# One pool of seven PSUM banks and explicit places for value units and jobs in a two-branch attention kernel

**Profile.** One profiled execution on the slowest core, in us unless ns is written; L12 is line 12 of the kernel. 1 busy time (PEld: TensorE's weight loads), 2 busy tenths in 40 slices (PEclk: granted clock), 3 DMA queues, 4 the chain that ended last, 5 costly groups with the idle time before them and its releaser, 6 DMA issues.

```text
span 666.6 us, 11655 instructions
## 1 busy us (share of the span) xinstructions
PE 623.5 (94%) x4222; PEld 289.1 (43%) x4222; DVE 378.0 (57%) x1094; ACT 463.4 (70%) x531; POOL 105.9 (16%) x257
## 2 busy tenths in 40 slices
PE   6879889999999999999999999999999899999996
PEld 5655333333333333333333333343333456565564
DVE  6798876476455636646564673655552366533433
ACT  1458767888898788889878888988988634422221
POOL 4486002102100310210021021022001310000000
PEclk8989999999999999999999999999999999999999
DMA  3003214113031220407223040221000000000000
GB/s 89 1 0 49 33 19 64 24 27 55 12 49 22 45 39 11 65 4 188 34 35 49 3 64 13 37 44 24 1 3 1 1 0 1 17 0 17 2 16 16
DMA packets 17527, 19.52 MB, mean 29 GB/s; under 512 B 6720, under 2 KB 14144, under 8 KB 17472
## 3 DMA queue, kind: packets, MB, share of 16 engines
q1 hardware_dynamic: 15072, 18.50, 15.6%
q10 hardware_dynamic: 2400, 0.30, 0.3%
HBM read 3.84 MB, written 1.05 MB: 7 GB/s over the span
## 4 chain that ended last, share of the span: by engine, by line
PE 75%; ACT 12%; DVE 8%; issue 3%; DMA 1%; SPq 0%; POOL 0%; ACTq 0%; DVEq 0%; POOLq 0%
PE ps L1354 26%; PE ps L1335 20%; ACT probs L726 10%; PE ps L1440 7%; PE ps L1425 5%; PE ps L1426 5%; PE ps L1265 4%; PE ps L1302 3%; PE ps L1288 1%; PE ps L1284 1%; DVE probs L1201 1%; DVE xn L825 1%; DVE masked_scores L887 1%; PE ps L1236 1%; DMA x_tok<-in_x 1%
## 5 line engine op out<-in xcount | busy, mean ns | idle before, releaser
L726 ACT ACTIVATE probs<-ps 128x1024 f32<-128x1024 f32 (+2 forms) x416 | 391.9, 991 | 74.0 <-PE ps L1335 71.9
L887 DVE CUSTOM_DVE_ANT_0 masked_scores<-ps,mask_q 128x384 bf16<-128x384 f32 (+3 forms) x256 | 111.7, 488 | 66.9 <-PE ps L1265 65.6
L1354 PE MATMUL ps<-probs,v_cos_pad 128*32 128x512 f32 x1024 | 136.4, 605 | 0.0
L1335 PE MATMUL ps<-q_cos_t,k_cos_t 64*128 64x512 f32 x512 | 122.7, 477 | 4.7 <-ACT probs L726 4.4
L601 POOL TENSOR_SCALAR_AFFINE_SELECT probs<-probs 128x512 f32<-128x512 f32 x64 | 40.4, 637 | 402.2 <-ACT probs L726 402.2
L1335 PEld LDWEIGHTS ps<-q_cos_t,k_cos_t 64*128 64x128 f32 x512 | 47.8, 183 | 122.8 <-ACT probs L726 84.0
L891 DVE TENSOR_REDUCE neg_piece<-ps 128x1 f32<-128x512 f32 x128 | 82.4, 686 | 31.6 <-PE ps L1265 31.0
L1335 PE MATMUL ps<-q_causal_t,k_causal_t 64*128 64x512 f32 (+3 forms) x384 | 72.5, 415 | 13.5 <-ACT probs L726 12.8
L775 ACT ACTIVATE probs<-ps 128x512 f32<-128x512 f32 x48 | 28.5, 596 | 79.3 <-PE ps L1426 71.7
L1354 PE MATMUL ps<-probs,v_causal_pad 128*32 128x512 f32 (+3 forms) x768 | 78.5, 496 | 0.3 <-POOL probs L601 0.3
L1335 PEld LDWEIGHTS ps<-q_causal_t,k_causal_t 64*128 64x128 f32 x384 | 32.9, 183 | 91.2 <-ACT probs L726 66.2
(11 more groups left out here) (153 smaller groups left out, 459.9 us busy)
## 6 DMA issues: line engine op xcount, KB each, us to landing
q_causal_t<-parts_t_rope SPq DMA_DIRECT2D x64, 64.0 KB
q_cos_t<-parts_t_cos SPq DMA_DIRECT2D x56, 64.0 KB
k_cos_t<-parts_t_cos SPq DMA_DIRECT2D x28, 64.0 KB
k_cos_t<-parts_t_cos SPq DMA_DIRECT2D x56, 32.0 KB
parts_cos<-in_w SPq DMA_DIRECT2D x2, 768.0 KB, 5.5
x_tok<-in_x SPq DMA_DIRECT2D x4, 256.0 KB, 4.4
k_causal_t<-parts_t_rope SPq DMA_DIRECT2D x16, 64.0 KB
k_causal_t<-parts_t_rope SPq DMA_DIRECT2D x32, 32.0 KB
```

The source lines that it names most:

```text
L726: act.activation(step_probs(n), step_scores(n), ACT.Exp).then_inc(probs_ready, 1)
L887: ins = dve.tensor_tensor_reduce(out=masked_scores[:, head % 2, at:at + keys], in0=scores, in1=mask_q[:, BANK - keys:BANK], scale=-1.0, sc ...
L1335: ins = pe.matmul(slot(n)[:, i, at:at + width], rounded(keys[:, j * P:(j + 1) * P]), rounded(queries[:, q0:q0 + width]), start=True, stop= ...
L1354: ins = pe.matmul(acc[32 * h:32 * h + 32, lo:], v, unit_probs(n)[:, h, lo:], start=j == 0, stop=True, skip_group_check=True)
```

**Starting point.**

- three runs, us: 668.32, 671.62, 673.11 (median 671.62)
- profiled execution: span, us: 666.6
- TensorE (PE) busy: 623.5 us, 94%
- ScalarE (ACT) busy: 463.4 us, 70%
- VectorE (DVE) busy: 378.0 us, 57%
- chain that ended last: PE 75%, ACT 12%, DVE 8%, issue 3%
- exponentials (L726): 391.9 us busy, 74.0 us idle before them, 71.9 of it for scores (L1335)

**Computes.**

```python
xn = layernorm(x)
# branch 1: cosine attention, 16 heads of 8
q, k = l2norm(heads(xn @ Wq.T)), l2norm(heads(xn @ Wk.T))
a1 = softmax(g_scale * q @ k.T) @ heads(xn @ Wv.T)
# branch 2: rotary causal attention (16 query heads, 4 key heads), then a mixture of 4 experts, top 2
y  = xn + causal_attention(rmsnorm(xn, g1), wq, wk, wv, wo)
y  = y + moe(rmsnorm(y, g2), gate, w1, w2, w3)
out = x + a1 + y
```

**Patch.** Banks 0 to 6 become one pool: at build time each score step takes the two neighbouring banks, and each job the one or two banks, that by an assumed time of reading come free first. The sums move to bank 7. The step behind which each value unit runs is now a table, the same in every iteration, and each job has an explicit step and a place ahead of (0) or behind (1) that step's value units; a negative step lies in the iteration before. In the first iteration and for the first ten maxima of the second, the old steps stay. Two waits guard banks 0 and 4 behind the loop. The core of the diff:

```diff
-def unit_steps(iters):
-    at = []
-    for n in range(iters * UNITS_AN_ITERATION):
-        it, u = divmod(n, UNITS_AN_ITERATION)
-        last = it * STEPS + LAST_STEP[u]
-        step = last + (3 if on_diagonal(u) else 2)
-        if n:
-            step = max(step, at[-1] + (3 if UNITS[u][2] == 0 else 1))
-        at.append(step)
...
-UNIT_STEP = unit_steps(ITERS)
+UNIT_STEPS = (5, 7, 9, 12, 14, 16, 18, 20, 23, 25, 27, 29, 29, 31, 32, 34, 36, 40, 41, 41, 44, 46, 47, 49, 51, 53, 55, 55)
+UNIT_STEP = [it * STEPS + step for it in range(ITERS) for step in UNIT_STEPS]
...
-EARLY_STEPS = (30, 32, 34, 36, 38, 40, 42, 44, 47, 49)
-MAX_STEPS = (8, 10, 12, 14, 16, 18, 20, 22)
+MAX_PLACES = ((-28, 1), (-22, 1), (-21, 1), (-19, 1), (-17, 1), (-12, 1), (-7, 0), (-6, 1), (-3, 0), (-1, 0), (1, 0), (5, 0), (8, 1), (11, 1), (13, 1), (15, 0), (17, 0), (19, 1))
+OUT_PLACES = ((38, 1), (43, 0), (59, 0), (63, 1))
+NEG_MAX_PLACE = (22, 1)
+ROPE_PLACES, COS_PLACES = ((-9, 0), (3, 0)), ((22, 1), (22, 1))
 FIRST_MAX_STEPS = (6, 7, 8, 10, 11, 13, 14, 16, 17, 18, 19, 20, 21, 22, 23, 25, 26, 27)
...
-    out = [(37, 0, ("out", it, 1)), (46, 0, ("out", it, 2))]
...
-        out += [(24, 0, ("out", it - 1, 3)), (24, 0, ("out", it, 0)), (26, 0, ("neg_max", it, 0))]
...
-            out += [(3, 0, ("rope", it + 1, 0)), (4, 0, ("rope", it + 1, 1))]
-            out += [(step, 0, ("cos", it + 1, n)) for n, step in enumerate((26, 28))]
...
-SLOTS = ((0, 1), (2, 3))
-AUX_BANKS = (5, 6, 7)
+FREE_AT = {0: -9.0, 1: -9.0, 2: 0.3, 3: 0.3, 4: 1.5, 5: 1.5, 6: 1.5}
+SUMS_BANK = 7
+READ_AFTER = {"scores": (2.0, 2.0), "max": (1.2, 2.0)}
...
+def _later(pair):
+    return max(FREE_AT[bank] for bank in pair), -min(FREE_AT[bank] for bank in pair), pair
+
+def _take(at, kind):
+    after = READ_AFTER.get(kind, (1.3,))
+    if kind == "scores":
+        banks = min(((bank, bank + 1) for bank in range(6)), key=_later)
+    else:
+        banks = sorted(sorted(FREE_AT, key=lambda bank: (FREE_AT[bank], bank))[:len(after)])
+    for bank, steps in zip(banks, after):
+        FREE_AT[bank] = at + steps
+    return banks
...
-        _step = _n % STEPS
-        SLOT.append(_step % 2)
-        STEP_READ.append(_read(SLOTS[SLOT[_n]]))
-        for _bank in SLOTS[SLOT[_n]]:
+        SLOT.append(_take(_n, "scores"))
+        STEP_READ.append(_read(SLOT[_n]))
+        for _bank in SLOT[_n]:
             _exps[_bank] = _n + 1
...
-        acc = ps[:, 4, :]
+        acc = ps[:, SUMS_BANK, :]
...
             pe.wait_ge(probs_ready, ITERS * STEPS)
+            pe.wait_ge(aux_read, LAST_FILL_OF[0])
             transpose_f(0)
+            pe.wait_ge(aux_read, max(LAST_FILL_OF[4], fills_through("out", ITERS - 1, 2)))
             pe.wait_ge(sums_copied, 4 * ITERS)
             transpose_attention(2)
```

More of the change, by code:

```diff
@@ L113 @@
 MAX_JOBS = [(pair, fill) for fill in range(len(MAX_FILLS)) for pair in range(2)]
-EARLY = 10
 FIRST_JOBS = [("rope", 0, 0), ("rope", 0, 1)]
-EARLY_STEPS = (30, 32, 34, 36, 38, 40, 42, 44, 47, 49)
-MAX_STEPS = (8, 10, 12, 14, 16, 18, 20, 22)
+MAX_PLACES = ((-28, 1), (-22, 1), (-21, 1), (-19, 1), (-17, 1), (-12, 1), (-7, 0), (-6, 1), (-3, 0), (-1, 0), (1, 0), (5, 0), (8, 1), (11, 1), (13, 1), (15, 0), (17, 0), (19, 1))
+OUT_PLACES = ((38, 1), (43, 0), (59, 0), (63, 1))
+NEG_MAX_PLACE = (22, 1)
+ROPE_PLACES, COS_PLACES = ((-9, 0), (3, 0)), ((22, 1), (22, 1))
@@ L121 @@
 FIRST_MAX_STEPS = (6, 7, 8, 10, 11, 13, 14, 16, 17, 18, 19, 20, 21, 22, 23, 25, 26, 27)
-def jobs_of(it):
-    more = it < ITERS - 1
-    out = [(37, 0, ("out", it, 1)), (46, 0, ("out", it, 2))]
[L129 to L132, removed]
-    else:
-        out += [(step, 0, ("max", it, EARLY + n)) for n, step in enumerate(MAX_STEPS)]
-        out += [(24, 0, ("out", it - 1, 3)), (24, 0, ("out", it, 0)), (26, 0, ("neg_max", it, 0))]
-        if more:
-            out += [(3, 0, ("rope", it + 1, 0)), (4, 0, ("rope", it + 1, 1))]
-            out += [(step, 0, ("cos", it + 1, n)) for n, step in enumerate((26, 28))]
[L139 to L144, removed]
@@ L147, with max_place @@
[L147 to L150, removed]
+FIRST_NEG_MAX_PLACE, FIRST_ROPE_PLACES, FIRST_COS_PLACES = (29, 0), ((12, 0), (15, 0)), ((30, 1), (31, 1))
+EARLY, EARLY_STEPS = 10, (30, 32, 34, 36, 38, 40, 42, 44, 47, 49)
+def max_place(it, n):
+    if it == 0:
+        return FIRST_MAX_STEPS[n], 0
+    if it == 1 and n < EARLY:
+        return EARLY_STEPS[n] - STEPS, 0
+    step, place = MAX_PLACES[n]
+    return (max(step, n - EARLY), place) if it == 1 else (step, place)
@@ new lines, in jobs_of @@
+def jobs_of(it):
+    base = it * STEPS
+    out = [(base + step, place, ("out", it, n)) for n, (step, place) in enumerate(OUT_PLACES)]
+    if it == ITERS - 1:
+        out[2] = (base + 46, 0, ("out", it, 2))
+    out += [(base + step, place, ("max", it, n)) for n in range(len(MAX_JOBS)) for step, place in (max_place(it, n),)]
+    step, place = NEG_MAX_PLACE if it else FIRST_NEG_MAX_PLACE
+    out += [(base + step, place, ("neg_max", it, 0))]
+    if it < ITERS - 1:
+        for kind, places in (("rope", ROPE_PLACES if it else FIRST_ROPE_PLACES), ("cos", COS_PLACES if it else FIRST_COS_PLACES)):
+            out += [(base + step, place, (kind, it + 1, n)) for n, (step, place) in enumerate(places)]
+    else:
+        out += [(base + 3, 0, ("att", it, 0)), (base + 4, 0, ("att", it, 1)), (base + 28, 0, ("wo", it, 0)), (base + 32, 0, ("wo", it, 1))]
+    return out
@@ L151 @@
+JOBS = [(min(step, END), place if step < END else 0, job) for it in range(ITERS) for step, place, job in jobs_of(it)]
+JOBS = [(-1, 0, job) for job in FIRST_JOBS] + sorted(JOBS, key=lambda x: (x[0], x[1], x[2][0] == "max", x[2]))
 JOBS_AT = {}
@@ L170, in _add_job @@
     FIRST_FILL.append(len(FILL_BANK))
-    for i in range(2 if kind == "max" else 1):
+    for bank in [2 + len(FILL_BANK)] if step < 0 else _take(step + place / 2, kind):
         m = len(FILL_BANK)
[L173 to L176, removed]
         FILL_READ.append(_read((bank,)))
@@ L191 @@
             _add_job(_job)
+LAST_FILL_OF = dict(_fills)
 FILLS = len(FILL_BANK)
@@ L301, in slot @@
         def slot(n):
-            return ps[:, SLOTS[SLOT[n]][0]:SLOTS[SLOT[n]][0] + 2, :]
+            return ps[:, SLOT[n][0]:SLOT[n][0] + 2, :]
         x_landed = [sem(f"x_landed{i}") for i in range(CHUNKS)]
@@ L1317, in score_step @@
                 if 2 <= n <= 4:
-                    warm_up(WARM_UP, 5)
+                    warm_up(WARM_UP, SUMS_BANK)
                 if n % STEPS == COS_STEPS:
```

**Estimate beforehand.** The prediction took TensorE and ScalarE waiting for each other as the bound: 17 us visible plus up to 21 us hidden waits, 38 us in all; a third, 13 us, would go, from 671.6 to 658.6 us, range 645 to 674 us.

**Effect.** Four runs after the change took 639.80, 639.84, 641.18 and 646.47 us, median 640.51; the kernel before took 669.97 us beside them (four runs, 666.82 to 673.11). The profiled execution's span is 638.1 us.

The account below looks back on a forecast made before the run.

Parts of the forecast that it names:

- What bounds the kernel: In the loop, TensorE with ScalarE close behind; only the time in which they wait for each other can go.
- waits hide under the modelled ends of matmuls: Weight loads waited for exponentials 176 times in 350 us of the loop; most waits lie hidden under the last matmul's modelled end.
- 17 us of visible waits: TensorE idle at score steps for exponentials: 12.9 us in 31 waits in 350 us, 17 us over the loop.
- up to 21 us of hidden ones: The other 145 weight-load waits at up to 0.11 us each: 16 us at most, up to 21 us over the loop.
- only a third of the 38 us would go: Jobs compete with scores for banks and later value units tie up probability buffers, so 13 us of 38 go.
- the places make the load more even: Moving value units and jobs between steps of the loop evens their load; no separate size given.
- The way to slower, 687 us: Later value units delay exponentials needing their buffers: two waits of about 1 us in each of eight iterations, near 687 us.

**Why the prediction had the right direction and too small a size.**

The change made the kernel 4.1% faster, 669.97 to 640.51 us, where 658.6 us with a range of 645 to 674 was forecast. The main cause is the third step of lead. At the new places of jobs and value units the pool lets a score step start while the exponentials of the two steps before it are still due, and that is worth about 19 us: with everything of the change in place and scores held to a lead of two steps (only the exponential of the step before may still be due), the kernel took 659.73 us; held to three, 642.00 us; held to neither, 640.51. The new places without the pool took 661.51 us, so the places alone give about 7 us and the lead the rest. The lead pays only at these places: with the same banks and job places, but the value units at their old steps, the kernel took 680.52 us.

- **What bounds the kernel: right.** The prediction said that TensorE and ScalarE wait for each other and that only this can go. No matmul and no exponential went; the idle time before the exponentials fell from 74.0 to 52.1 us, and TensorE's visible idle time from 43.1 to 30.1 us. Of the 28.5 us by which the span fell, 27.1 lie in the loop, between its first and last exponential.
- **That waits hide under the modelled ends of matmuls: right in kind, but not as counted and priced.** The prediction added 17 us of visible waits and up to 21 us of hidden ones, 38 us in all; the hidden ones were 145 waits of weight loads at 0.11 us at most. Measured, TensorE lost 13.0 us of visible idle time and 15.5 us of "busy" time, 28.5 us together. That a wait can show as busy time is shown by the kernel held to a lead of two steps: the same 4222 matmuls were busy 618.5 us, against 608.0. But the counted waits did not become fewer: between 140 and 490 us the weight loads of scores waited for exponentials 157 times in the changed kernel, 7 of them visible at the matmuls, so 150 hidden ones against 145; over the whole run it is 185 (194 less 9) against 184 (226 less 42). And 0.11 us was no upper bound. It was 0.54 us, the spacing of two score steps of which the second waits, less 0.43 us, the spacing from a score step to a value unit. The matmuls of those two score steps took 1.05 us together, and in the changed kernel two with no wait between them take 0.73, so that one wait hid 0.3 us and 38 us was no ceiling.
- **That only a third of the 38 us would go: wrong, and this is the step that failed.** This term of the sum was 13 us and measured 28.5, three quarters of the 38. The third rested on two costs for which no row had a price: jobs competing with scores for banks, and later value units holding the probability buffers. Both were nearly absent. In the changed kernel scores waited 0.5 us for VectorE to read a job's bank, and exponentials waited 1.7 us for value units. The costs appear once only half of the places are changed: with the old value unit steps, scores waited 15.3 us for VectorE (680.52 us); with the old job places, exponentials waited 5.6 us for value units and the scores 7.2 us for VectorE (686.51 us). Those two kernels are slower than the one before the change. As the 0.11 us was too small too, how the miss divides between the share and the price is not known.
- **That the places make the load more even: not shown.** No run took the evenness alone. Counted from the tables of places for the third to sixth iteration, with durations from the traces (about 1.0 us a value unit, less for the narrower ones on the diagonal, 0.43 a score step or a product for maxima, 0.57 a set of transposes, an estimate), the most work in two consecutive steps is 3.3 us before and 3.6 after, and in eight steps 11.6 and 11.2. What the job places do is to leave banks to the scores: 88 of 208 score steps may lead by three or more, against 24 of 208 with the same pool at the old job places. With the pool alone, all places old, the kernel took 671.93 us, a ratio of 1.004: no gain.
- **The way to slower, 687 us, by exponentials waiting for value units behind the scores: it did not come** (1.7 us in two waits of the whole run), although the value units come up to four steps later, where the prediction read three. The time came near it with the old job places, 686.51 us, but only in part on this way. Exponentials waited 5.6 us for value units there; they also waited 81.5 us for scores, against 71.9 before the change, and the scores waited 7.2 us for VectorE, where before they never did, and 21.8 us for exponentials, against 17.1.

The Trainium skill, "Perfetto Trace Analysis", section "Matmuls" (under "Optimizing Tensor Performance"), says that independent matmul groups should rotate through different PSUM banks, so that the emptying of one overlaps the next. On the gain from overlap the runs agree: with the same banks, 659.73 us at a lead of two steps and 642.00 at three. More banks to rotate through gave nothing by themselves, 671.93 us with the pool alone.

What stays open: why VectorE empties job banks late when only the value units go back to their old steps, what in the places gives the 7 us on fixed banks, and how much each hidden wait costs.

**What to carry to other kernels.**

Where two engines of nearly equal load pass tiles through a small set of buffers, count for each step how many steps back the buffer it takes was last read; that lead, and not the number of buffers in the pool, says what a pool can give. Here one more step of lead was worth 3%, and more than that nothing that was measured. It is no promise: the same leads came with 680.52 us when the value units stood at their old steps. Bank choice and program order belong together: change both and measure them together, because a part of the change can look useless or harmful (the pool alone 671.93 us, the whole without the new value unit steps 680.52, without the new job places 686.51) while the whole wins.

**What the runs showed of the hardware that was not expected.**

Waits at the front of a matmul group can show as busy time and not as idle time. Holding the scores to a lead of two steps lengthened the span from 638.1 to 657.6 us. The busy time of TensorE rose from 608.0 to 618.5 us, with the same 4222 matmuls at a mean granted clock of 0.99 or more in both; only the other 9.0 us showed as idle time.

The weight loads show waits where the matmuls do not: before the change they waited 176 times for exponentials at scores between 140 and 490 us, the matmuls 31 times. But their number says little of what can be gained: after the change it was still 157, while the matmuls waited 7 times and 15.5 us of busy time had gone.
